# Attention units in pairs on TensorE and in the copies out of PSUM, and later rotary tables made by GpSimd

**Profile.** How to read it: one execution, slowest core, us unless ns; L and a number is a source line. 1 busy time by engine, 2 the same in 40 slices (tenths; PEclk the granted TensorE clock), 3 DMA queues, 4 the chain that set the end, 5 groups by cost and what they waited for, 6 DMA issues and landing times.

```text
span 606.9 us, 18389 instructions; the slowest of 8 cores (602.8 to 606.9 us)
## 1 busy us (share of the span) xinstructions
PE 567.5 (94%) x6237; PEld 420.6 (69%) x6237; DVE 539.1 (89%) x2223; ACT 499.3 (82%) x1658; POOL 470.1 (77%) x522
## 2 busy tenths in 40 slices
PE   5647989999999999999999999999999999999983
PEld 5314767777777777777777777777777777777762
DVE  3388989999999999999999999999999999999745
ACT  1216878998998988998988998988988988998972
POOL 1138989799779799779798879798879797889721
PEclk9759999999999999999999999999999999999998
DMA  5731231321333221333311333321233321121100
GB/s 132 185 95 46 56 83 50 70 54 41 85 99 101 69 53 44 90 94 106 71 53 44 82 93 106 76 54 41 79 97 102 75 54 42 42 54 43 46 21 22
DMA packets 60098, 43.21 MB, mean 71 GB/s; under 512 B 16103, under 2 KB 59110, under 8 KB 60006
## 3 DMA queue, kind: packets, MB, share of 16 engines
q1 hardware_dynamic: 60006, 42.05, 25.9%
HBM read 18.10 MB, written 0.33 MB: 30 GB/s over the span
## 4 chain that ended last, share of the span: by engine, by line
PE 58%; DVE 30%; ACT 5%; DMA 2%; POOL 2%; issue 1%; SPq 1%; ACTq 0%; DVEq 0%
PE bank L947 18%; PE bank L1029 7%; PE bank L1087 6%; PE bank L1112 6%; PE bank L1073 5%; DVE scores L633 5%; PE bank L1058 5%; PE bank L978 5%; DVE rot_memory L587 4%; DVE sumsq L571 4%; DVE rot_memory L585 3%; PE bank L1000 3%; DVE bank L586 2%; DVE rot_memory L592 2%; DVE sumsq L597 2%; ACT probs L869 2%
## 5 line engine op out<-in xcount | busy, mean ns | idle before, releaser
L947 PE MATMUL bank<-wqkv,X 128*128 128x512 f32 x480 | 210.1, 520 | 12.8 <-DVE rot_memory L592 9.8
L731 POOL TENSOR_TENSOR rnorm<-sumsq,half_neg 128x8 f32<-128x8 f32 x120 | 196.9, 1640 | 5.4 <-DVE sumsq L597 4.9
L869 ACT ACTIVATE probs<-scores,rowmin 128x96 f32<-128x96 f32 x480 | 174.7, 374 | 0.2
L709 POOL TENSOR_TENSOR probs<-probs,rsum 128x384 f32<-128x384 f32 x120 | 99.1, 826 | 63.7 <-DVE rsum L602 62.2
L633 DVE CUSTOM_DVE_ANT_0 scores<-bank,masks,rnorm 128x96 f32<-128x96 f32 x480 | 121.4, 308 | 4.8 <-PE bank L1112 2.6
L825 ACT ACTIVATE square<-bank 128x512 f32<-128x512 f32 x120 | 71.9, 599 | 56.3 <-PE bank L947 55.5
L869 ACT ACTIVATION_READ_ACCUMULATOR probs<-scores,rowmin 128x1 f32 x480 | 96.0, 200 | 0.0
L1058 PEld LDWEIGHTS bank<-ident,probs 128*96 128x96 f32 x480 | 56.0, 126 | 54.5 <-issue 50.3
L947 PEld LDWEIGHTS bank<-wqkv,X 128*128 128x128 f32 x480 | 74.6, 192 | 27.2 <-issue 14.9
L722 POOL TENSOR_TENSOR rot_memory<-rot_memory 128x256 f32<-128x256 f32 x120 | 87.6, 730 | 0.6
L1029 PE MATMUL bank<-pT,vs_memory 96*64 96x64 f32 x1920 | 82.2, 228 | 0.9 <-ACT pT L852 0.9
(11 more groups left out here) (113 smaller groups left out, 853.7 us busy)
## 6 DMA issues: line engine op xcount, KB each, us to landing
vs_memory<-raw_memory SPq DMA_DIRECT2D x120, 96.0 KB, 2.0
wqkv<-in_Wqkv SPq DMA_DIRECT2D x24, 384.0 KB, 3.7
vs_memory<-raw_memory SPq DMA_DIRECT2D x120, 64.0 KB, 2.1
wo<-in_Wo SPq DMA_DIRECT2D x6, 512.0 KB, 7.2
vs_memory<-raw_memory SPq DMA_DIRECT2D x96, 32.0 KB, 1.9
w<-in_W SPq DMA_DIRECT2D x6, 341.0 KB
w<-in_W SPq DMA_DIRECT2D x6, 128.0 KB
vs_memory<-no_keys SPq DMA_DIRECT2D x24, 32.0 KB, 1.9
```

Of the source, the lines that this page charges most:

```text
L709: pool.tensor_tensor(probs[:, r], probs[:, r], rsum[:, r, :, None].broadcast_to([P, QH, GK]), ALU.mult).then_inc(probs_done, 1)
L731: pool.tensor_tensor(rnorm[:, u % NORM_RING, :], sumsq[:, r, 1, :], half_neg[:, 0:2 * QH], ALU.pow).then_inc(rnorm_done, 1)
L869: last = act.activation(probs[:, u % PROB_RING, h, :], scores[:, u % SCORE_RING, h, :], ACT.Exp, bias=rowmin[:, u % SCORE_RING, h:h + 1], ...
L947: return pe.matmul(dst, X[:, WIN + t * P:WIN + (t + 1) * P], wqkv[:, l % 2, j, columns].rearrange("p a n -> p (a n)"), start=True, stop=True)
```

**Starting point.**

| what | us |
|---|---|
| median of 3 runs | 608.64 (608.47 to 608.78) |
| the profiled execution's own time | 608.85 |
| its span on the slowest core | 606.9 (other cores from 602.8) |
| PE, DVE, ACT, POOL busy in the span | 567.5, 539.1, 499.3, 470.1 |
| the same in the 480 us from 100 to 580 | 476.82, 453.55, 434.37, 405.99 |
| projections of queries and keys, from 100 to 580 | 208 matmul passes = 104 units, two passes each |
| the four operations that make the rotation on DVE, start of the first (322.96) to end of the last (324.64) | 1.68 |
| projection of queries and keys (320.66) to the next group (321.62) | 0.96 |
| chain that ended last | PE 58%, DVE 30%, ACT 5%, POOL 2% of the span |
| granted TensorE clock from 100 to 580 | 1.00 |

**Task.**

```python
def attn_layer(x, Wqkv, qs, ksc, Wo):           # x: tokens shifted in half of the features
    q, k, v = heads(x @ Wqkv)                   # 16 heads of 64, D = 128
    q = l2norm(q) * qs; k = l2norm(k) * ksc
    q = q * cos * scale + rotate_half(q) * sin * scale
    k = k * cos / scale + rotate_half(k) * sin / scale
    # each query sees itself and the 32 keys before it
    sim = where(mask, -max, 8 * q @ k.T)
    return softmax(sim) @ v @ Wo
def ffn_layer(x, g, bln, W1, b1, W2, b2):       # 128 -> 2 x 341 -> 128
    a, gate = split((layernorm(x) * g + bln) @ W1 + b1)
    return a * gelu(gate) @ W2 + b2
for i in range(6):
    x = attn_layer(shift_tokens(x), ...) + x
    x = ffn_layer(shift_tokens(x), ...) + x
```

**Patch.** The values of two units (2k and 2k+1) are computed one after the other in odd slots, into the two halves of the bank that also takes the transposed probabilities, and one ScalarE copy of 512 columns keeps both. The scores of two units, and after them the products with the values of two units, also follow one another in odd slots; the outputs of a pair are kept by one copy of 512 columns in even slots. Both transposes of probabilities of a pair and both output products are in even slots. VectorE keeps no values any more. The tables of layers 2 to 5 are made by GpSimd in slots 7, 11 and 19 of the layer before instead of by VectorE, and the DMA of their scales is issued earlier. The work on each engine is otherwise the same. In the last part of the diff (TensorE's loop) the removed lines are left out.

```diff
-RAW_RING, V_RING, ROT_RING, NORM_RING, SCORE_RING, PROB_RING, PT_RING, O_RING = 6, 5, 3, 5, 2, 3, 2, 2
+RAW_RING, V_RING, ROT_RING, NORM_RING, SCORE_RING, PROB_RING, PT_RING, O_RING = 6, 6, 3, 5, 2, 3, 2, 2
...
-        V_PS = bank[3][:, 512 - QC:512]
-        assert QH // 2 * GK <= 512 - QC
+        S_COLS = QH // 2 * GK
+        assert 2 * S_COLS <= 512
...
+        VP_LAG, PP_LAG, OO_LAG, OP_LAG = V_LAG + 1, PT_LAG - 1, O_LAG + 1, O_LAG + 2
...
+        POOL_TABLES = {7: (0, 1), 11: (2, 3), 19: (4,)}
+        SCALES_AT = 13
...
+            load_scales(1)
...
-                        load_scales(l)
                         load_attention(l)
+                    if m == SCALES_AT and l + 1 < DEPTH:
+                        load_scales(l + 1)
...
-            def keep_v(n):
-                if (u := unit(n, V_LAG)) is not None:
-                    dve.wait_ge(v_done, u + 1)
-                    dve.wait_ge(s_done, through(n, S_LAG))
-                    dve.wait_ge(*copied(u - (RAW_RING - QUADS)))
-                    dve.tensor_copy(raw[:, u % RAW_RING, :], V_PS).then_inc(v_kept, 1)
-
             def keep_o(n):
-                if (u := unit(n, OT_LAG)) is not None:
-                    dve.wait_ge(o_done, u + 1)
-                    dve.tensor_copy(oT[:, u % O_RING, :], QO_PS[:, 0:2 * P]).then_inc(o_kept, 1)
+                if (u := unit(n, OP_LAG)) is not None:
+                    dve.wait_ge(o_done, u + 2)
+                    dve.tensor_copy(oT[:].rearrange("p r c -> p (r c)"), QO_PS[:]).then_inc(o_kept, 2)
 
             for n in range(SLOTS):
                 l_now = parts(n)[0]
...
 
                     l, t, j = parts(u)
                     r = u % SCORE_RING
-                    dve.wait_ge(s_done, u + 1)
-                    for h in (1, 3, 0, 2):
-                        if h == 0:
-                            wait(dve, v_kept, through(n - 1, V_LAG))
+                    dve.wait_ge(s_done, (u // 2 + 1) * 2)
+                    for h in range(QH):
+                        first = r * S_COLS + (h // 2) * GK
                         last = dve.tensor_tensor_reduce(
-                            scores[:, r, h, :], S_PS[h % 2][:, (h // 2) * GK:(h // 2 + 1) * GK], masks[:, t, :],
+                            scores[:, r, h, :], S_PS[h % 2][:, first:first + GK], masks[:, t, :],
                             rnorm[:, u % NORM_RING, h:h + 1], 3e38, ALU.add, ALU.min, rowmin[:, r, h:h + 1])
...
-                    keep_v(n)
 
                 if n < TILES - 1:
                     make_table(0, n + 1)
-                if n < UNITS - UL and n % UL in TABLE_SLOTS:
+                if n < UL and n in TABLE_SLOTS:
...
+            def make_table(l, t):
+
+                pool.wait_ge(scales_in[l % 2], (l // 2 + 1) * NSCALES * 16)
+                pool.wait_ge(tables_set, l * TILES)
+                pool.wait_ge(rot_done, (l - 1) * UL)
+                pool.tensor_tensor(tables[:, l % 2, t], rotary_sb[:, t],
+                                   scales[:, l % 2, :, None, :].broadcast_to([P, 2, 2, DH]),
+                                   ALU.mult).then_inc(tables_set, 1)
...
+                if UL <= n < UNITS - UL:
+                    for t in POOL_TABLES.get(n % UL, ()):
+                        make_table(n // UL + 1, t)
...
-                    act.wait_ge(v_done, u + 1)
-                    wait(act, s_done, through(n, S_LAG))
+                if (u := unit(n, VP_LAG)) is not None:
+                    act.wait_ge(v_done, u + 2)
                     if u >= RAW_RING - QUADS:
-                        act.wait_ge(*copied(u - (RAW_RING - QUADS)))
-                    act.activation(raw[:, u % RAW_RING, :], V_PS, ACT.Copy).then_inc(v_kept, 1)
+                        act.wait_ge(*copied(u - 2))
+                        act.wait_ge(*copied(u - 1))
+                    r = u % RAW_RING
+                    act.activation(raw[:, r:r + 2, :].rearrange("p r c -> p (r c)"), PT_PS[:], ACT.Copy).then_inc(v_kept, 2)
 
             def keep_o(n):
-                if (u := unit(n, OT_LAG)) is not None:
-                    act.wait_ge(o_done, u + 1)
-                    act.activation(oT[:, u % O_RING, :], QO_PS[:, 0:2 * P], ACT.Copy).then_inc(o_kept, 1)
+                if (u := unit(n, OP_LAG)) is not None:
+                    act.wait_ge(o_done, u + 2)
+                    act.activation(oT[:].rearrange("p r c -> p (r c)"), QO_PS[:], ACT.Copy).then_inc(o_kept, 2)
+
+            def keep_pT(u):
+
+                act.wait_ge(pT_done, u + 1)
+                act.activation(pT[:, u % PT_RING], PT_PS[0:GK, :], ACT.Copy).then_inc(pT_kept, 1)
 
             def take_squares(n):
                 if (u := unit(n, 0)) is not None:
...
             for n in range(SLOTS):
                 if n == 3:
...
-                if not squares_first(n) and not (n < UNITS and chunk(n, 3) is not None):
+                if n % 2 == 0 and not (n < UNITS and chunk(n, 3) is not None):
                     keep_o(n)
                 if (f := chunk(n, 3)) is not None:
                     gelu(f, 0)
                     gelu(f, 1)
                 if not squares_first(n):
                     take_squares(n)
-                if (u := unit(n, PT_LAG)) is not None:
-                    act.wait_ge(pT_done, u + 1)
-                    act.activation(pT[:, u % PT_RING], PT_PS[0:GK, :], ACT.Copy).then_inc(pT_kept, 1)
+                if n % 2 == 0 and unit(n, PT_LAG) is not None:
+                    keep_pT(n - PT_LAG)
...
+                second_pT = n % 2 == 0 and unit(n, PP_LAG) is not None
+                if second_pT and chunk(n, 3) is not None:
+                    keep_pT(n - PP_LAG)
...
-                            keep_o(n + 1)
...
+                if second_pT and chunk(n, 3) is None:
+                    keep_pT(n - PP_LAG)
+                if n % 2 == 1:
                     keep_v(n)
...
+            def values(u):
+                l, t, j = parts(u)
+                side = u % 2 * QC
+                project(PT_PS[:, side:side + QC], l, t, j, slice(2, 3)).then_inc(v_done, 1)
+
+            def score_products(u):
+                l, t, j = parts(u)
+                pe.wait_ge(qk_kept, u + 1)
+                for c in range(QH // 2):
+                    first = u % SCORE_RING * S_COLS + c * GK
+                    for side, g in TURNS:
+                        rows = slice(64 * side, 64 * side + 64)
+                        keys = t * P + g * GQ
+                        last = pe.matmul(S_PS[side][g * GQ:(g + 1) * GQ, first:first + GK],
+                                         qk_sb[rows, j, c, WIN + keys:WIN + keys + GQ],
+                                         qk_sb[rows, j, 2 + c, keys:keys + GK], start=True, stop=True)
+                last.then_inc(s_done, 1)
+
+            def outputs(u):
                 pe.wait_ge(*copied(u))
+                o = u % O_RING * 2 * P
                 for c in range(QH // 2):
                     for side, g in TURNS:
-                        h = 2 * c + side
-                        last = pe.matmul(QO_PS[64 * side:64 * side + 64, c * P + g * GQ:c * P + (g + 1) * GQ],
+                        h, q = 2 * c + side, o + c * P + g * GQ
+                        last = pe.matmul(QO_PS[64 * side:64 * side + 64, q:q + GQ],
                                          vs[:, u % V_RING, g, h * DH:(h + 1) * DH],
                                          pT[:, u % PT_RING, h * P + g * GQ:h * P + (g + 1) * GQ], start=True, stop=True)
                 last.then_inc(o_done, 1)
...
 
 
             for n in range(SLOTS):
+                even = n % 2 == 0
                 if n < UNITS and (f := chunk(n, 3)) is not None:
                     up(f, 1)
+                if unit(n, 0) is not None:
+                    queries_and_keys(n)
                 if (f := chunk(n, 4)) is not None:
                     down(f)
+                if even and (u := unit(n, PT_LAG)) is not None:
+
+                    wait(pe, v_kept, through(n - 1, V_LAG))
+                    if n > UNITS:
+                        wait(pe, pT_kept, u)
+                    transpose_probs(u)
                 if (f := chunk(n, 2)) is not None:
                     to_features(f)
                 if (u := unit(n, QT_LAG)) is not None:
                     if n >= UNITS:
                         pe.wait_ge(qsum_done, u + 1)
 
+                    if even:
+                        wait(pe, o_kept, through(n - 1, O_LAG))
+                    if not even or n <= OO_LAG:
                         wait(pe, qk_kept, u)
+                    transpose_qk(u)
+                if even and (u := unit(n, OP_LAG)) is not None:
                     if unit(n, QT_LAG) is None:
+                        pe.wait_ge(o_kept, u + 2)
+                    output_product(u)
+                    output_product(u + 1)
+                if even and (u := unit(n, PP_LAG)) is not None:
+
+                    wait(pe, pT_kept, u)
+                    transpose_probs(u)
```

(85 more changed lines are left out.)

1 line of the change is left out of this document (removed).

**Predicted.** TensorE was taken to set the pace, busy 476.82 of 480 us in the slots. From 608.6 us, 20 won at gaps between groups and 13 lost to waits gave about 601 us, range 589 to 613.

**Effect.** The edit cost 2.1% of the run time.

The kernel after the change takes 621.25 us (median of 4 runs, 620.96 to 621.67) where the kernel before takes 608.67: a ratio of 1.0208, 95% interval 1.019 to 1.0225. It is 12.6 us slower. The profiled execution took 621.09 us, with a span of 619.3 us on the slowest core; the others are from 615.5. Every time in this document is taken from fast runs: two further ones, of 693.14 us (tables alone) and 645.18 us (the control), are left out, because in them the cores of one die had a granted clock of 0.81 and 0.89 instead of 0.97.

What follows compares the result with a forecast made beforehand.

Steps and rivals of the forecast that it cites:

- The gaps between groups: Borders between TensorE's groups of passes (scores, outputs, values): pairing saves 0.17 us a unit, 20 us in all.
- The loop of projection, squares and rotation in even slots: Even slots hold 3.2 us of PE work, the loop needs about 3.6: PE waits 0.4 us in 7 of 10, 17 us.
- PE wins part of the sum back in the longer odd slots; I count 13 us lost: Odd slots, 4.3 us of plain PE work: part of the 17 us of even-slot waits is regained, leaving 13 lost.
- ScalarE gives up ... 0.15 us a unit: ScalarE's copies: two of 0.374 us become one of 0.599, twice in each pair, saving 0.15 us a unit.
- Neither then bounds: VectorE loses about 15 us of copies and tables, GpSimd gains about as much; neither sets the pace.
- The way named for the other side: Late squares and same-slot query-key copies stop PE in odd slots too, 0.3 us a pair: 615 to 620 us; slower 0.26.

Runs made afterwards that it cites:

- the control: Kernel before, without pairs, with the query-cosine product written to SBUF so the next projection waits for one rotation operation fewer: 608.7 us, ratio 1.0003.

**Why the prediction was wrong.**

Measured: 621.25 us for 608.67, 12.6 us slower (ratio 1.0208, 1.019 to 1.0225), where 601 us was forecast, with 589 to 613 as the range.

**The main cause.** In pairs TensorE's own work became shorter, by about 4 us a layer, but TensorE now waits 7.0 us in each layer, where it had waited next to nothing. VectorE, ScalarE and GpSimd, which had been busy 94%, 90% and 85% of the time and hidden behind a TensorE at 99%, could not follow its new order. Shown by two kernels in which these three engines have less to do (no gelu table loads, part of the query work left out) and TensorE the same: with the pairs it took 592.0 us, without them 597.3, so the pairs pay there, while with the full work they cost 17 us (621.25 against 604.3 with the tables alone). Where the new order fails is read from the waits: its even slots are short (3.2 us of TensorE's own work), and in the odd ones the second unit of a pair needs its inputs sooner than before.

**The gaps between groups, 20 us to be won: right, and a little small.** Forecast were 0.14 us a unit from scores and outputs and 0.03 from the values. Measured from start to start, a pair's scores take 0.82 us for twice 0.49, its outputs 1.08 for twice 0.61 to 0.62, its values 0.96 for twice 0.53 to 0.54: 0.2 us a unit, 4.1 us a layer, 25 us in six layers.

**The loop of projection, squares and rotation in even slots: right in kind, a little small.** Forecast: 0.4 us in 7 of 10 even slots. Measured: 0.36 to 0.66 us in seven even slots of a layer, 3.4 us, or about 20 us in six layers, for the 17 counted.

**"PE wins part of the sum back in the longer odd slots; I count 13 us lost": this step failed.** It took 4 us off the 17 and put the waits in odd slots at nothing. Nothing is won back, and the odd slots with feed-forward work wait another 3.6 us a layer, over 21 us in six layers, the largest error of the sum: 1.4 ahead of the scores, whose second unit is copied in the same slot; 1.3 at the normalized chunk; 0.8 at the down product. No reason was given for winning back; the near one, that in a long odd slot the others catch up, doesn't hold. In an odd slot of 6.84 us VectorE was busy 6.42, ScalarE 6.34 and GpSimd 6.58, and their idle time came in the slot of 3.92 us behind it (3.11, 2.39 and 2.90 busy), where the single bank of queries and keys lets them be only one projection behind. That this unevenness costs time by itself is not shown: with the feed-forward work moved from the long slot to the short one (5.00 and 5.79 us) the kernel took 625.3 us. In a layer 7.0 us of waits less the 0.6 of the tables-alone kernel, less the 4.1 won, would be 2.3 us; the layers differ by 2.6 (91.8 and 89.2), and 0.3 stays without an account.

**"ScalarE gives up ... 0.15 us a unit": wrong, by the reading of a length.** Two copies of 256 columns were counted at 0.374 us each and one of 512 at 0.599, the lengths of their records. From start to start they take 0.27 and 0.48 us, so joining two saves 0.06. ScalarE's busy time went from 499.3 to 497.7 us, where 18 us less were foreseen.

**"Neither then bounds", of VectorE and GpSimd: wrong.** VectorE's busy time fell by 10.4 us and GpSimd's rose by 12.8. With the tables alone moved to GpSimd, the kernel took 604.3 us (0.9937 of before): VectorE had been holding TensorE up around the table slots already, and 8 us less on it gave 4. In pairs it and GpSimd still hold TensorE up. With the bank of queries and keys freed by one operation earlier, a plain even slot fell by 0.33 us and the odd one behind it rose by 0.29, as the transposes then waited for GpSimd's scaled keys, whose four operations take 3.8 us in a row in a slot of 3.9; in the odd slots with feed-forward work the 0.33 us went to waits for VectorE's normalized chunk. That kernel took 619.7 us, and the same edit without pairs gave nothing (608.7). With the wait ahead of the feed-forward products taken away by another order, the wait moved to ScalarE's copy and the kernel took 624.8.

**The way named for the other side came true.** It was that late squares and same-slot copies stop TensorE in odd slots too, by 0.3 us a pair more, 615 to 620 us. It came to 621, with 0.36 us a pair. ScalarE's part was sized: without its table loads the kernel with pairs took 612.05 us, 9.2 less (8 by the ratios to the kernel before, which was 1.0 us faster beside that run), and the wait for the copy of queries and keys ahead of the scores was gone, while those for VectorE stayed (10.7 + 3.4 + 1.3 us). "ScalarE activation tables: per-element evaluation and per-set limits" of the Trainium skill, section "What a function is on this engine", says that functions of different table sets are one load of 1283 ns apart. The trace agrees: 1.28 us each, and 16 loads ahead of the gelus and 16 ahead of the exponentials from 100 to 580 us.

**What stays open.** VectorE's and GpSimd's parts in the remaining 20 us (612.05 to 592.03) were not told apart. A run with GpSimd's power for the keys alone, on top of the bank freed early, was to do so; it took 622.8 us, but in it 30 of 120 sums of VectorE were stretched by GpSimd's operations. Nor was the kernel without pairs run without table loads alone, so the 9.2 us are the loads' price in the pairs kernel, not the share of them that the pairs brought. By the starts of the layers the pairs cost, against the tables alone, 1.9 us in the first layer, 3.0 in the second, 4.1 in the third and 2.6 in the fourth and fifth. In the third one slot took 5.19 us, where its like in other layers take 3.54: ScalarE waited 2.4 us for the copies of values by DMA, once. Why the second differs is not known.

**What to carry to other kernels.**

Where one engine is at 99% and the others at 85 to 95%, a shorter schedule for the first is worth only the room of the second, and the room has to be read slot by slot: here GpSimd's four operations take 3.77 us in a row in a plain slot of 3.92, and three such slots had VectorE busy 3.71 and ScalarE 3.63 us in the mean. In this kernel, in which one buffer links the engines, grouping work into every second slot gave a short slot that the others could not meet, and a long one in which they had no room either; look for what the second half of a group needs sooner than before. Take an operation's price from start to start where the next one overlaps it, and not from the length of its record. When a wait is taken away and the time stays, ask which engine comes next before counting the wait as the cause: four single edits here moved waits, and only the pair of runs with all the others lighter settled it.

**What the runs showed of the hardware.**

Running 32 passes of one kind on TensorE in one group instead of two of 16 saved 0.16 us with the scores and 0.14 to 0.16 with the outputs, though the passes are the same. A ScalarE copy out of PSUM on 128 partitions holds the engine for 0.27 us with 256 columns and 0.48 with 512, where the records are 0.37 and 0.58 us long. The fp32 power of GpSimd takes 1.64 us for 8 columns and 1.01 for 4, on 128 partitions. A VectorE sum with both inputs in SBUF took up to 0.89 us instead of 0.415 when it fell together with GpSimd's scaling of keys, and ended 0.28 us after that; within GpSimd's power it kept its 0.41 to 0.42 us.
